# A block's high digits in one activation and its low digits in one subtraction, through two whole stages

**Profiler page.** One profiled execution on the slowest core, in us unless ns is written; L12 is line 12 of the kernel. 1 busy time (PEld: TensorE's weight loads), 2 busy tenths in 40 slices (PEclk: granted clock), 3 DMA queues, 4 the chain that ended last, 5 costly groups with the idle time before them and its releaser, 6 DMA issues.

```text
span 964.7 us, 15721 instructions
## 1 busy us (share of the span) xinstructions
PE 880.6 (91%) x6308; PEld 818.6 (85%) x6308; DVE 535.1 (55%) x559; ACT 556.5 (58%) x982; POOL 118.1 (12%) x173
## 2 busy tenths in 40 slices
PE   0277899899899999999999999999999999999997
PEld 0166899799899999999999998989988888888885
DVE  5262251051141434165333146999988888888885
ACT  2834423325424254628866557854488787787785
POOL 4010200010000101012222103312100000000000
PEclk9999999999999999999999999999999999999999
DMA  9999999999999999999999999899999999999910
GB/s 342 418 421 420 422 418 403 414 416 405 423 416 417 415 415 419 421 420 419 419 422 417 416 420 416 348 414 363 339 423 418 397 387 390 391 385 388 388 69 33
DMA packets 53799, 373.39 MB, mean 387 GB/s; under 512 B 6096, under 2 KB 6224, under 8 KB 9312
## 3 DMA queue, kind: packets, MB, share of 16 engines
q1 hardware_dynamic: 52416, 368.14, 93.8%
q0 software_dynamic: 1312, 4.26, 1.3%
HBM read 368.18 MB, written 4.19 MB: 386 GB/s over the span
## 4 chain that ended last, share of the span: by engine, by line
PE 68%; DMA 27%; ACT 3%; SPq 1%; issue 1%; DVE 0%; POOL 0%; ACTq 0%
PE main_ps L900 33%; DMA block_sb<-adj 14%; PE main_ps L929 11%; PE main_ps L937 11%; PE main_ps L931 10%; DMA guest_sb<-rows_adj 7%; DMA block_sb<-rows_adj 4%; DMA guest_sb<-adj 2%; ACT block_sb L1008 1%; ACT guest_sb L1008 1%; PE turn_ps L946 1%; PE z_ps L878 1%; PE main_ps L910 1%; SPq L732 1%; SPq L729 1%
## 5 line engine op out<-in xcount | busy, mean ns | idle before, releaser
L900 PE MATMUL main_ps<-z_sb,block_sb 128*128 128x129 f32 (+1 forms) x3712 | 432.7, 277 | 21.0 <-DMA block_sb<-adj 20.0
L900 PEld LDWEIGHTS main_ps<-z_sb,block_sb 128*128 128x128 f32 x3712 | 424.8, 193 | 25.5 <-DMA block_sb<-adj 25.1
L1008 ACT ACTIVATE block_sb<-block_sb 128x2048 f32<-128x2048 f32 (+3 forms) x101 | 146.2, 1449 | 186.3 <-DMA block_sb<-rows_adj 186.3
L806 DVE TENSOR_TENSOR low_sb<-block_sb,high_sb 128x1024 fp32r<-128x1024 f32 x174 | 206.0, 1228 | 24.8 <-ACT high_sb L1040 24.3
L778 DVE TENSOR_TENSOR total_sb<-total_sb,main_ps 128x516 f32<-128x516 f32 (+1 forms) x98 | 67.5, 689 | 242.2 <-PE main_ps L900 242.1
L1040 ACT ACTIVATE high_sb<-block_sb 128x1024 fp32r<-128x1024 f32 x174 | 173.9, 1050 | 47.2 <-issue 37.6
L929 PE MATMUL main_ps<-high_sb,zhi_sb 128*128 128x512 f32 x456 | 180.1, 395 | 0.0
L931 PE MATMUL main_ps<-high_sb,zlo_sb 128*128 128x512 f32 x456 | 178.0, 390 | 0.0
L937 PE MATMUL main_ps<-low_sb,zhi_sb 128*128 128x512 f32 x456 | 122.5, 390 | 0.0
L900 PE MATMUL main_ps<-z_sb,guest_sb 128*128 128x129 f32 (+1 forms) x832 | 100.7, 281 | 17.4 <-issue 11.0
L900 PEld LDWEIGHTS main_ps<-z_sb,guest_sb 128*128 128x128 f32 x832 | 98.1, 197 | 18.2 <-issue 11.3
(11 more groups left out here) (55 smaller groups left out, 452.6 us busy)
## 6 DMA issues: line engine op xcount, KB each, us to landing
block_sb<-adj SPq DMA_DIRECT2D x203, 1024.0 KB, 9.1
block_sb<-rows_adj SPq DMA_DIRECT2D x74, 1024.0 KB, 10.4
guest_sb<-adj SPq DMA_DIRECT2D x53, 1024.0 KB, 7.9
guest_sb<-rows_adj SPq DMA_DIRECT2D x17, 1024.0 KB, 9.2
x_sb<-x SPq DMA_DIRECT2D x16, 256.0 KB, 9.6
out<-y_sb POOLq DMA_DIRECT2D x16, 256.0 KB, 4.4
wT_sb<-wT SPq DMA_DIRECT2D x1, 64.0 KB, 2.4
bias_sb<-b POOLq DMA_DIRECT2D x1, 64.0 KB, 7.0
```

The lines of the kernel that those rows point to most:

```text
L806: nc.vector.tensor_tensor(low_sb[slot_of[n]][:, 2 * h:2 * h + 2], slot_ap(slot_of[n])[:, 2 * h:2 * h + 2], high_sb[(2 * k + h) % HALVES][: ...
L900: mm = nc.tensor.matmul(stat_tile(pair, c, width), tile[:, a, c * P:(c + 1) * P], z_sb[:, j, a, 0:width], start=first and a == 0 and c % 2 ...
L1008: nc.scalar.activation(piece, piece, ACT.Copy, accum_out=pieces_sb[:, s % 2, a, which:which + 1]).then_inc(pieces_done, 1)
```

**Old kernel.**

| | before |
|---|---|
| time, median of 3 runs (lowest to highest) | 965.67 us (964.91 to 966.86) |
| profiled execution: its time, its span | 966.45 us, 964.7 us |
| TensorE (PE) busy | 880.6 us, 91% of the span |
| VectorE (DVE) busy | 535.1 us, 55% |
| ScalarE (ACT) busy | 556.5 us, 58% |
| loads (q1), share of 16 DMA engines | 93.8% |
| high digits, L1040, half a block each | 174 + 54 activations, mean 1050 and 1052 ns |
| low digits, L806, half a block each | 174 + 54 subtractions, mean 1228 and 1221 ns |
| TensorE's waits, the longest sums | 32.1 us for VectorE (row sums), 20.0 us for loads |

**Task.**

```python
h = jnp.maximum(_layernorm(x, axis=-1), 0.0)          # x: 8192 x 128
A_hat = adj + jnp.eye(n)                              # n = 8192, float32
d_inv_sqrt = A_hat.sum(axis=1) ** (-0.5)
A_norm = d_inv_sqrt[:, None] * A_hat * d_inv_sqrt[None, :]
x = x + (A_norm @ h) @ W.T + b
```

**Modification.** The stages become two, each a whole block. ScalarE writes a block's high digits with one activation, VectorE its low digits with one subtraction, and TensorE signals once, after the last of its eight high passes. The scheduler gets other durations and another rule for when a stage is free. The passes of TensorE and their operands stay as they were.

```diff
+STAGES = HALVES // 2
...
-                self.add("ACT", ("hi", k), 2.15, (w, 4), ...
-                self.add("DVE", ("lo", k), 2.55, (w, 1), ("hi", k))
+                self.add("ACT", ("hi", k), 1.97, (w, 4), ...
+                self.add("DVE", ("lo", k), 2.42, (w, 1), ("hi", k))
...
-        OVERLAP_US = {("hi", "lo"): 1.0, ("lo", "spl"): 1.6}
+        OVERLAP_US = {("lo", "spl"): 1.6}
...
+                    if kind == "hi" and len(self.splits) >= STAGES:
+                        k = self.splits[len(self.splits) - STAGES]
...
+                        first = max(first, self.began["spl", k] + 1.9, done["lo", k] + 0.1)
...
-                for h in range(2):
-                    dve.wait_ge(high_ready, 2 * k + h + 1)
-                    nc.vector.tensor_tensor(low_sb[slot_of[n]][:, 2 * h:2 * h + 2], slot_ap(slot_of[n])[:, 2 * h:2 * h + 2],
-                                            high_sb[(2 * k + h) % HALVES][:], ALU.subtract).then_inc(low_ready, 1)
+                dve.wait_ge(high_ready, k + 1)
+                nc.vector.tensor_tensor(low_sb[slot_of[n]][:], slot_ap(slot_of[n]), high_sb[k % STAGES][:],
+                                        ALU.subtract).then_inc(low_ready, 1)
...
-                for h in range(2):
-                    high = high_sb[(2 * k + h) % HALVES]
-                    pe.wait_ge(high_ready, 2 * k + h + 1)
...
-                    mm.then_inc(highs_used, 1)
+                high = high_sb[k % STAGES]
+                pe.wait_ge(high_ready, k + 1)
                 for a in range(TILES):
-                    if a % 2 == 0:
-                        pe.wait_ge(low_ready, 2 * k + a // 2 + 1)
+                    nc.tensor.matmul(bank, zhi_sb[j][:, a], high[:, a],
+                                     start=first and a == 0, stop=False, skip_group_check=True)
+                    mm = nc.tensor.matmul(bank, zlo_sb[j][:, a], high[:, a],
+                                          start=False, stop=False, skip_group_check=True)
+                mm.then_inc(highs_used, 1)
+                pe.wait_ge(low_ready, k + 1)
+                for a in range(TILES):
                     mm = nc.tensor.matmul(bank, zhi_sb[j][:, a], low[:, a],
                                           start=False, stop=last and a == TILES - 1, skip_group_check=True)
                 mm.then_inc(splits_done, 1)
...
-                for h in range(2):
-                    if 2 * k + h >= HALVES:
-                        act.wait_ge(highs_used, 2 * k + h - HALVES + 1)
-                        act.wait_ge(low_ready, 2 * k + h - HALVES + 1)
-                    nc.scalar.activation(high_sb[(2 * k + h) % HALVES][:], slot_ap(slot_of[n])[:, 2 * h:2 * h + 2],
-                                         ACT.Copy).then_inc(high_ready, 1)
+                if k >= STAGES:
+                    act.wait_ge(highs_used, k - STAGES + 1)
+                    act.wait_ge(low_ready, k - STAGES + 1)
+                nc.scalar.activation(high_sb[k % STAGES][:], slot_ap(slot_of[n]), ACT.Copy).then_inc(high_ready, 1)
```

More of the change, by code:

```diff
@@ L266, in list_loads @@
                 before = self.bank_before[self.group_of[k]]
-                self.add("ACT", ("hi", k), 2.15, (w, 4), ("load", k), ("zsc", j), *summed, *([before] if before else []))
-                self.add("DVE", ("lo", k), 2.55, (w, 1), ("hi", k))
+                self.add("ACT", ("hi", k), 1.97, (w, 4), ("load", k), ("zsc", j), *summed, *([before] if before else []))
+                self.add("DVE", ("lo", k), 2.42, (w, 1), ("hi", k))
                 self.add("PE", ("spl", k), 2.72, (w, 1), ("lo", k), ("zlo", j))
@@ L398, in run @@
                     user = None
-                    if kind == "hi":
-                        place, late = 2 * len(self.splits) - HALVES, False
-                        for h in range(2):
[L403 to L412, removed]
+                    if kind == "hi" and len(self.splits) >= STAGES:
+                        k = self.splits[len(self.splits) - STAGES]
+                        if ("spl", k) not in self.began or ("lo", k) not in done:
                             continue
+                        first = max(first, self.began["spl", k] + 1.9, done["lo", k] + 0.1)
                     elif kind == "lo" and self.splits[low_count] != key[1]:
@@ L569, in preln_gcn_kernel @@
         tail_places = [block_at + TAIL_AT * slot_bytes + k * (slot_bytes // 2) for k in range(2 * len(TAIL_ENDS))]
-        high_sb = [nc.alloc_sbuf_tensor_at(f"high{k}_sb", [P, 2, STRIP], F32R, offset=tail_places[k])
-                   for k in range(HALVES)]
+        high_sb = [nc.alloc_sbuf_tensor_at(f"high{k}_sb", [P, TILES, STRIP], F32R, offset=tail_places[2 * k])
+                   for k in range(STAGES)]
         zhi_sb, zlo_sb = {}, {}
@@ L924, in split_product @@
                 pe.wait_ge(zlo_ready, zlo_place[j])
-                for h in range(2):
-                    high = high_sb[(2 * k + h) % HALVES]
-                    pe.wait_ge(high_ready, 2 * k + h + 1)
[L928 to L932, removed]
-                    mm.then_inc(highs_used, 1)
-                for a in range(TILES):
-                    if a % 2 == 0:
-                        pe.wait_ge(low_ready, 2 * k + a // 2 + 1)
+                high = high_sb[k % STAGES]
+                pe.wait_ge(high_ready, k + 1)
+                for a in range(TILES):
+                    nc.tensor.matmul(bank, zhi_sb[j][:, a], high[:, a],
[5 more added lines that the diff above has]
+                for a in range(TILES):
                     mm = nc.tensor.matmul(bank, zhi_sb[j][:, a], low[:, a],
@@ L1033, in block_high @@
                 if k == 0:
-                    for q in range((HALVES + 1) // 2):
+                    for q in range(STAGES):
                         wait_slot_left(act, TAIL_AT + q)
-                for h in range(2):
-                    if 2 * k + h >= HALVES:
-                        act.wait_ge(highs_used, 2 * k + h - HALVES + 1)
-                        act.wait_ge(low_ready, 2 * k + h - HALVES + 1)
-                    nc.scalar.activation(high_sb[(2 * k + h) % HALVES][:], slot_ap(slot_of[n])[:, 2 * h:2 * h + 2],
-                                         ACT.Copy).then_inc(high_ready, 1)
+                if k >= STAGES:
+                    act.wait_ge(highs_used, k - STAGES + 1)
+                    act.wait_ge(low_ready, k - STAGES + 1)
+                nc.scalar.activation(high_sb[k % STAGES][:], slot_ap(slot_of[n]), ACT.Copy).then_inc(high_ready, 1)
             def take(g):
```

**Outcome.**

| | before | after |
|---|---|---|
| time, median of 6 runs (lowest to highest) | 965.83 us (964.91 to 966.86) | 970.34 us (968.04 to 974.44) |
| profiled execution: its time, its span | 966.45 us, 964.7 us | 970.69 us, 968.6 us |
| high digits, ScalarE | 228 activations, mean 1.05 us | 114 activations, mean 1.915 us (87) and 1.917 us (27) |
| low digits, VectorE | 228 subtractions, mean 1.23 us | 114 subtractions, mean 2.308 us (87) and 2.290 us (27) |

The account below looks back on a forecast made before the run. The prediction took loads to bind up to about 593 us, then TensorE almost to the end. Savings off the path and TensorE without gaps summed to zero, a microsecond either way from the new order: 965.6 us, between 962.8 and 969.5 us.

Parts of the forecast that it names:

- The saving lies on engines that are not last, so it brings nothing.: From 593.22 us TensorE sets the path; one fixed cost each of ScalarE and VectorE per block, 114 blocks, gains nothing.
- Of 2.6 us of slack, 0.9 us remain, and TensorE runs without gaps.: Around 792 to 800 us, slack before the low passes falls from 2.6 to 0.9 us; TensorE stays without gaps.
- An order that the scheduler works out anew is worth a microsecond either way.: On the path, the plan's new order of the work adds a microsecond either way to a sum of zero.
- An activation that is late by a copy or a scaling eats most of the slack, but the transposes push TensorE's need back as well.: A finished group's copy or output's scaling delays an activation, eating most of 0.9 us; transposes beside it delay TensorE's need.
- The strongest way to be slower: waits of 0.4 us in each of about 16 mixed products between 593 and 700 us, to 972 us.: VectorE nearly full, 593 to 700 us: whole-block steps make 16 mixed products wait 0.4 us; 972 us; slower by over 0.2%: 0.28.

**Why the prediction was wrong.**

The forecast was no change, 965.6 us; the changed kernel took 970.34 us. The main cause of the loss: the scheduler, with its new durations and stage rule, put four outputs close together, and with two output buffers VectorE then stood still for a store to land. In the changed kernel the third output's addition waited 3.03 us for the first store and the fourth 0.81 us for the second; behind them TensorE, which sets the end, lost 1.40 + 0.58 + 0.15 = 2.13 us. With four output buffers in the same order those waits were gone, the kernel took 967.18 us, and the ratio to the kernel before fell from 1.0053 (1.0047 when it was run again) to 1.0009.

Point by point:

- *The saving lies on engines that are not last, so it brings nothing.* Right. With whole stages in the old order of the work the kernel took 966.1 us against 966.22 us, although ScalarE and VectorE each did 114 instructions fewer.
- *Of 2.6 us of slack, 0.9 us remain, and TensorE runs without gaps.* Both sizes were right, and the second half held in the steady part. There, in the changed kernel, one subtraction ran from 794.97 to 797.26 us, and the low passes that use it began at 798.20 us, 0.94 us later; with half stages in the same order two subtractions ran from 792.52 to 794.88 us, and their low passes began at 797.52 us, 2.64 us later. That TensorE runs without gaps failed where VectorE stopped for a store: 2.13 us.
- *An order that the scheduler works out anew is worth a microsecond either way.* This is the step that failed: its term was about 0, plus or minus 1 us, and it measured +4.5 us with whole stages (970.34 against 965.83 us, where whole stages by themselves cost nothing) and +1.5 us with half stages (967.73 against 966.22 us; ratio 1.0024). The prediction treated the order as noise about the sum. It is one list of work for each engine, issued strictly in turn; the first outputs moved from about 6 us apart (714.90, 721.15, 727.08 us) to about 3 us (714.85, 717.91 us, and then stopped), and a store landed only 5.9 to 7.0 us after its issue. The scheduler gives a store no time, so its plan showed no stop.
- *An activation that is late by a copy or a scaling eats most of the slack, but the transposes push TensorE's need back as well.* The neighbours were read from the order of before, where the outputs were far apart. The wait of an output's addition for its buffer was not among the terms at all.
- *The strongest way to be slower: waits of 0.4 us in each of about 16 mixed products between 593 and 700 us, to 972 us.* The time came close, but not by this way. From 600 to 700 us TensorE stayed busy for all 100 us; the gaps lay between 723 and 735 us.

The two parts of the change work together. In the new order VectorE waits nearly as long for the stores with half stages (2.54 + 0.84 us) as with whole ones (3.03 + 0.81 us), but with half stages only 0.4 + 0.3 us of it reaches TensorE, in place of 1.4 + 0.7 us. So the order makes the stop, and with whole stages more of it comes through. For the wait on low digits (0.3 against 0.7 us) the smaller slack is the likely reason. The transpose's wait (0.4 against 1.4 us) is another matter, as it is for an output's addition: half of the difference, 0.53 us, is a store that was issued sooner after the first output's transposes, the other half, 0.46 us, one that was over sooner after its issue, which no run ties to the stages.

Not settled: of the 4.5 us, TensorE's waits behind the stores show 2.13 us. In that profile the span is 3.9 us longer than before (968.6 against 964.7 us); the rest is 1.1 us less of TensorE's work done in the first 600 us, where loads hold it up (520.9 us, 132.05 + 193.80 + 195.03, in place of 522.0 us, 132.37 + 193.92 + 195.71), and 0.65 us more busy time in all (881.21 against 880.56 us). Up to 600 us the profiles in the new order have between 520.4 us (half stages, four buffers) and 522.3 us (whole stages, four buffers, the fastest of its 12 executions), with 521.1 us when the changed kernel was run again; the two in the old order have 522.0 and 522.2 us. So the order may cost up to a microsecond there, or this is spread of the load stream from run to run; neither was tested by itself. Both kernels in the new order with four buffers lie 0.08 and 0.09% above the kernel before, with intervals that reach zero, and leave the same question open.

**What to carry to other kernels.**

A change of durations in a scheduler that fixes the order of all engines is a change of the whole kernel: before its arithmetic is judged, set the two orders side by side and look for work of one sort that now comes in a bunch, such as outputs that share two buffers. A buffer that a store must leave needs the store's landing time as measured under the loads (here 5.9 to 7.0 us), in the scheduler or in the number of buffers; here the scheduler had none, which did no harm in the old order, where the first outputs lie some 6 us apart. And slack that is "enough" in the steady state is also cover for a stop elsewhere: halving the instructions saved 0.15 us a block on VectorE, which does not set the end, and gave away 1.7 us of slack.

**What the hardware showed that was not expected.**

In the changed kernel a store of 256 KB landed 2.3 us after its issue at the very end, when no load was left, but 5.9 to 7.0 us after it between 712 and 735 us, while 1 MB loads kept the DMA engines busy; when it was run again the same four stores took 5.1 to 7.3 us. (The Trainium skill, "DMA: Bandwidth & Descriptors", section "Anatomy of one DMA", gives about 2.0 us and the bytes at 436 GB/s; an estimate from that is 2.6 us, near the 2.3 us at the end; beside the loads the measured 5.9 to 7.0 us is what counts. Its section "Issuing engines are not separate DMA queues" says that transfers from all issuing engines run on the same 16 DMA engines and interleave; the longer landing beside the loads agrees with that, though no run changes the loads alone.)
